# Attention block on one core: the high parts of the odd probability tiles move from GpSimd to ScalarE

### What does this kernel compute?

```python
def _L0_conv_ref(x, gn_gamma, gn_beta, qkv_w, qkv_b, proj_w, proj_b):
    b, c, h, w = x.shape                      # 16, 512, 32, 32
    hd = c // NUM_HEADS                       # 64
    hw = h * w                                # 1024
    xn = group_norm(x, gn_gamma, gn_beta)     # 32 groups
    qkv = jnp.einsum('oc,bchw->bohw', qkv_w, xn) + qkv_b[None, :, None, None]
    q, k, v = jnp.split(qkv, 3, axis=1)
    ...
    scale = 1.0 / np.sqrt(hd)
    attn = jnp.einsum('bhdt,bhds->bhts', q, k) * scale
    attn = jax.nn.softmax(attn, axis=-1)
    h_attn = jnp.einsum('bhts,bhds->bhdt', attn, v).reshape(b, c, h, w)
    h_attn = jnp.einsum('oc,bchw->bohw', proj_w, h_attn) + proj_b[None, :, None, None]
    return x + h_attn
```

### Which lines change?

ScalarE makes the high part of both tiles of a pair: that of the even tile first, then the exponential of the tile two ahead, then the high part of the odd tile, and behind it the rest as before. GpSimd no longer makes high parts. One semaphore that counts all high parts takes the place of two, and VectorE waits on its count.

```diff
-            def low(K, k, highs):
-                dve.wait_ge(s_ph_odd if k % 2 else s_ph_even, highs)
+            def low(K, k):
+                dve.wait_ge(s_ph, K + 1)
...
-            def high_odd(b, k):
-                staged_free(pool, b, k)
-                pool.wait_ge(s_rcp, HALF_STEPS * b + k // 2 + 1)
-                hold(pool)
-                pool.tensor_scalar(ps[:, k % 4, 0, :], prob[:, prob_slot(k), :], rcp[:, k % 4:k % 4 + 1], 1.0,
-                                   ALU.mult, ALU.mult).then_inc(s_ph_odd, 1)
...
                 for k in range(0, STEPS, 2):
                     p = k // 2
-                    high_odd(b, k + 1)
                     if p == 0 and not first:
                         split(b, V, (0, 3), NCH * b - 1, fl[:, 1, :], None, 0, b * 8 + 3, 0)
...
-            def high_even(b, k):
+            def high(b, k):
                 staged_free(act, b, k)
                 act.wait_ge(s_rcp, HALF_STEPS * b + k // 2 + 1)
                 act.activation(ps[:, k % 4, 0, :], prob[:, prob_slot(k), :], ACT.Copy,
-                               scale=rcp[:, k % 4:k % 4 + 1]).then_inc(s_ph_even, 1)
+                               scale=rcp[:, k % 4:k % 4 + 1]).then_inc(s_ph, 1)
...
-                    high_even(b, k)
+                    high(b, k)
                     if more:
                         exp(K + 2, (k + 2) % STEPS, not (first and k == 0))
+                    high(b, k + 1)
                     if p % 2 == 0 and not (first and p < 4):
                         unit, u = unit_at(b, p - 1)
                         out_high(unit, parity(b if p >= 4 else b + 1), u)
                     if more:
                         exp(K + 3, (k + 3) % STEPS)
```

More of the change, by code:

```diff
@@ L128, in attention_block @@
         s_rcp = sem("s_rcp")
-        s_ph_even = sem("s_ph_even")
-        s_ph_odd = sem("s_ph_odd")
+        s_ph = sem("s_ph")
         s_pl = sem("s_pl")
@@ L510, in batch @@
                     dve.wait_ge(s_rcp, pair + 1)
-                    low(K, k, pair + 1)
+                    low(K, k)
                     if p % 2 == 0 and not (first and p < 4):
@@ L514, in batch @@
                         out_low(unit, parity(b if p >= 4 else b + 1), u)
-                    low(K + 1, k + 1, pair + 1)
+                    low(K + 1, k + 1)
                     if norm:
```

### What does the profiler show before the change?

How to read it: one execution, slowest core, us unless ns; L and a number is a source line. 1 busy time by engine, 2 the same in 40 slices (tenths; PEclk the granted TensorE clock), 3 DMA queues, 4 the chain that set the end, 5 groups by cost and what they waited for, 6 DMA issues and landing times.

```text
span 3546.7 us, 77478 instructions
## 1 busy us (share of the span) xinstructions
PE 3068.1 (87%) x26216; PEld 1952.6 (55%) x26216; DVE 3255.7 (92%) x4049; ACT 2302.2 (65%) x3453; POOL 1902.0 (54%) x1543
## 2 busy tenths in 40 slices
PE   4879989888898889988888888888889889898986
PEld 3546555555655556555565555555555565555653
DVE  7999999989999999989999899998999989999884
ACT  4666666766666666666666667666666666666663
POOL 3454655646555464654646456464554646556442
PEclk9999999999999999999999999999999999999998
DMA  2999999999999999999999999999999999999997
GB/s 78 170 172 182 188 187 192 189 179 192 181 193 184 187 193 181 189 177 194 195 182 195 175 194 191 185 188 176 189 183 193 196 175 187 183 197 191 169 198 157
DMA packets 2190349, 648.05 MB, mean 183 GB/s; under 512 B 2138432, under 2 KB 2138432, under 8 KB 2189888
## 3 DMA queue, kind: packets, MB, share of 16 engines
q1 hardware_dynamic: 2189888, 642.42, 99.0%
HBM read 71.84 MB, written 33.55 MB: 30 GB/s over the span
## 4 chain that ended last, share of the span: by engine, by line
DVE 32%; issue 27%; SPq 17%; PE 12%; DMA 7%; ACT 4%; DVEq 0%; ACTq 0%; POOL 0%; POOLq 0%
DVE ps L485 20%; SPq L585 14%; DMA pt<-ps 7%; DVE small L472 5%; PE mix L870 5%; PE acc L900 3%; PE scores L886 3%; DVE part L479 2%; ACT ps L748 2%; DVE on_lo L492 2%; SPq L544 1%; ACT prob L742 1%; SPq L556 1%; PE mix L858 1%; DVE xstat L377 1%
## 5 line engine op out<-in xcount | busy, mean ns | idle before, releaser
L742 ACT ACTIVATE prob<-scores,small 128x1024 f32<-128x1024 f32 x1024 | 1140.7, 1114 | 882.1 <-DVE ps L485 776.5
L485 DVE SCALAR_TENSOR_TENSOR ps<-prob,rcp,ps 128x1024 f16<-128x1024 f32 x1024 | 1685.6, 1666 | 11.4 <-POOL ps L683 6.1
L683 POOL TENSOR_SCALAR ps<-prob,rcp 128x1024 f16<-128x1024 f32 x512 | 577.4, 1128 | 1520.1 <-DVE rcp L481 771.9
L472 DVE TENSOR_REDUCE small<-scores 128x1 f32<-128x1024 f32 x1024 | 1205.4, 1219 | 126.6 <-PE scores L886 125.5
L900 PE MATMUL acc<-pt,v_hi 128*64 128x256 f16 x8192 | 752.9, 285 | 273.9 <-DMA pt<-ps 264.4
L748 ACT ACTIVATE ps<-prob,rcp 128x1024 f16<-128x1024 f32 x512 | 586.8, 1146 | 224.1 <-DVE rcp L481 197.3
L900 PEld LDWEIGHTS acc<-pt,v_hi 128*64 128x64 f16 x8192 | 453.3, 113 | 468.3 <-issue 458.8
L900 PE MATMUL acc<-pt,v_lo 128*64 128x256 f16 x4096 | 608.1, 283 | 0.0
L886 PE MATMUL scores<-k_hi,q_hi 64*128 64x512 f32 x2048 | 467.1, 453 | 124.7 <-ACT prob L742 115.0
L735 ACT ACTIVATE fl<-mix,bias,inv 128x512 f32<-128x512 f32 x505 | 389.0, 770 | 74.7 <-PE mix L870 70.7
L886 PE MATMUL scores<-k_hi,q_lo 64*128 64x512 f32 x2048 | 411.8, 398 | 0.0
(11 more groups left out here) (108 smaller groups left out, 3306.5 us busy)
## 6 DMA issues: line engine op xcount, KB each, us to landing
xs<-in_x SPq DMA_DIRECT2D x128, 256.0 KB, 3.5
hs<-in_x SPq DMA_DIRECT2D x128, 256.0 KB, 3.8
out<-hs SPq DMA_DIRECT2D x128, 256.0 KB, 3.4
pt<-ps SPq DMA_TRANSPOSE x1024, 4.8
pt<-in_L_conv_qkv_w SPq DMA_DIRECT2D x12, 256.0 KB, 2.6
pt<-in_L_conv_proj_w SPq DMA_DIRECT2D x4, 256.0 KB, 2.7
pt<-in_L_conv_gn_gamma SPq DMA_DIRECT2D x1, 256.0 KB, 3.9
pt<-in_L_conv_gn_beta SPq DMA_DIRECT2D x1, 256.0 KB, 4.5
```

What stands on the lines that cost most here:

```text
L472: dve.tensor_reduce(nmax[:, k % 4:k % 4 + 1], scores[:, k % RING, :], AX.X, ALU.max, negate=True).then_inc(s_max, 1)
L485: dve.scalar_tensor_tensor(out=ps[:, k % 4, 1, :], in0=prob[:, prob_slot(k), :], scalar=rcp[:, k % 4:k % 4 + 1], in1=ps[:, k % 4, 0, :], o ...
L683: pool.tensor_scalar(ps[:, k % 4, 0, :], prob[:, prob_slot(k), :], rcp[:, k % 4:k % 4 + 1], 1.0, ALU.mult, ALU.mult).then_inc(s_ph_odd, 1)
L742: act.activation(prob[:, prob_slot(k), :], scores[:, k % RING, :], ACT.Exp, bias=nmax[:, k % 4:k % 4 + 1], scale=1.0, accum_out=sums[:, k ...
```

### How fast was the old version?

| | |
|---|---|
| median of 3 runs | 3554.09 us (3542.61 to 3558.27) |
| the profiled execution | 3548.81 us, its span 3546.7 us |
| mean granted TensorE clock | 0.967 of full |
| TensorE matmuls | busy 3068.1 us, 87% |
| VectorE (DVE) | busy 3255.7 us, 92% |
| ScalarE (ACT) | busy 2302.2 us, 65% |
| GpSimd (POOL) | busy 1902.0 us, 54% |
| DMA | 648.05 MB, mean 183 GB/s |
| chain that ended last | DVE 32%, issue 27%, SPq 17%, PE 12%, DMA 7%, ACT 4% |
| of it by line | DVE low parts (L485) 20%, SP transposes (L585) 14% |

### What did the forecast say?

VectorE, busy 92% of the span, was taken to set the pace. Of perhaps 250 us freed there about 110 were let through: 3554 - 110 = 3444, predicted as 3445 us, range 3365 to 3550.

### Did it help?

The kernel needs nearly the same time, 0.38% less.

| | before | after |
|---|---|---|
| median | 3548.98 us (12 runs) | 3534.88 us (12 runs, 3530.1 to 3558.08) |
| profiled execution, span | 3546.7 us | 3531.3 us |
| VectorE busy | 3255.7 us | 3028.7 us, 86% |
| ScalarE busy | 2302.2 us | 2804.4 us, 79% |
| GpSimd busy | 1902.0 us | 1093.4 us, 31% |

The changed kernel takes 0.9962 of the time before, 95% interval 0.9949 to 0.9975. The medians differ by 14 us, where about 110 us were forecast; 3534.88 us lies inside the stated range of 3365 to 3550 us, near its upper end. The ratio lies within 0.5% of no change, an outcome that was given a chance of 0.11.

What follows compares the result with a forecast made beforehand.

Steps and rivals of the forecast that it cites:

- the low parts are stretched by GpSimd's work, and the change ends that: VectorE's low parts: about 407 us of stretching beside GpSimd's high parts; three pairs in four freed, perhaps 250 us.
- of 250 us freed, 110 reach the time: VectorE's relief: about 110 us let through, since TensorE is busy 3068 us and transposes keep GpSimd waiting 573 us.
- ScalarE has room, at no cost to the sum: ScalarE gains 587 us, making 2889 us, 5.6 us for each of 512 pairs against 6.9 now; its order fits.
- a slip of 0.1 to 0.4 us: ScalarE's second exp in a pair starts later by this much, as the high part ends about 3.7 us after the reciprocal.
- The case for slower: ScalarE's high part, waiting for a transposed slot, delays the second exp: 0.15 us on 512 pairs, 3630 us; chance of slower 0.11.

### Why the forecast had the direction but missed the size

**The outcome and its main cause.** The change made the kernel 0.4% faster, 14 us, although it freed VectorE of 227 us of busy time. The main cause is that the relief met a limit already in reach: the DMA transposes that carry the probability tiles to the product with V. With each transpose cut to half its bytes in both kernels, and every engine's instructions kept, the same change was worth 128 us (3477.85 to 3350.17 us). Most of what was left of the gain was then taken by the work put on ScalarE: a kernel that made no odd high parts at all took 0.9794 of the time before (medians 3486.86 and 3556.09 us on the same chip), so taking them off GpSimd gave 73 us by the ratio, and putting them on ScalarE took about 60 back.

**Step: the low parts are stretched by GpSimd's work, and the change ends that. Right.** They were forecast to be freed of about 250 us, a figure with no working behind it (the low parts' time above their minimum was put at 407 us and three pairs in four were to be freed, which would be 305); their busy time fell by 296 us (1685.6 to 1389.8), their median from 1431 to 1276 ns, at a minimum of 1268 in both kernels. The stretching went both ways. GpSimd's subtraction for K, which reads two tiles from SBUF as the low part does, took at worst 2347 ns before:

```profile
L666 POOL TENSOR_TENSOR k_lo<-fl,k_hi x126: 1262/1272/2347, 99.1 to 3407.7; 128x512 fp32r<-128x512 f32 x126
```

and 1279 ns after, when it no longer meets a low part:

```profile
L665 POOL TENSOR_TENSOR k_lo<-fl,k_hi x126: 1262/1267/1279, 99.4 to 3388.1; 128x512 fp32r<-128x512 f32 x126
```

The maxima, which read PSUM, kept 1219 and 1218 ns. What the step left out is that some collisions only moved: VectorE's operations other than low parts and maxima took 364.7 us before and 433.6 after, so its busy time fell by 227 us and not by 296. The Trainium skill, page "SBUF — State Buffer", section "SBUF: two separate sides", says that a VectorE operation with two SBUF inputs and a GpSimd operation that reads SBUF take a shared pair of ports in turn, the first one for its whole instruction while the other is fully blocked. The traces agree, though not to the last tenth: in one pair before, a subtraction lay 1.03 us over a low part, which took 2.11 us instead of 1.27, 0.84 us more.

**Step: of 250 us freed, 110 reach the time. Wrong; this step failed, and with it the next one.** The prediction saw what stood in the way (TensorE busy 3068 us, GpSimd waiting 573 us for slots that a transpose had to free) but put no number on it. Measured, removing GpSimd's part of the work, which freed VectorE of 301 us, shortened the kernel by 73 us; with half transposes the same removal freed 273 us and shortened it by 268 us. Of the 96 us between the 110 forecast and the 14 measured, about 37 belong to this step and about 60 to the next. A row that stood on the page before and was not used is the DMA share: 99.0% before, 99.6% after, 60.5% in the changed kernel with half transposes. The SyncE queue's 17% of the chain before became 28%. TensorE's busy time, the other suspect, was no limit: with 4096 of its matmuls left out the changed kernel took 3531.58 us.

**Step: ScalarE has room, at no cost to the sum. Wrong: its price was put at nothing.** Its 2889 us of forecast busy time were 2804.4, and it fits the span. But it was allowed a slip of 0.1 to 0.4 us only for the second exponential, and nothing was taken off the sum. The measured price is about 60 us with whole transposes and 140 us with half ones. About half of it is located, in the order of ScalarE's work: the copy out of the accumulator then stood behind the odd high part, so VectorE waited 73.8 us for it, against 11.3 before, and its small statistics operations were longer, one of them seen to run exactly beside a GpSimd subtraction. With that copy put ahead of the odd high part the wait was 15.5 us, those operations were short again (370.5 us for all but low parts and maxima, against 433.6), and the kernel took 3509.16 us, 0.9% less than the change as made. That run does not separate the wait from the longer operations. Where the rest of ScalarE's price arises was not isolated.

**The case for slower.** It was that ScalarE, waiting for a staging slot, would hold back the exponential behind it. ScalarE's high parts waited for transposes 2.0 us in all, 7 times. GpSimd had waited 573 us because it stood at that point early; ScalarE comes to it one exponential later. In one pair before, GpSimd got its slot and began at 1660.80 us, while ScalarE was still busy with that exponential until 1661.49 us, so ScalarE in its new order would have found the slot free. This is a reading of one pair.

**How the steps add up.** VectorE's idle time grew by 212 us (291 to 503): 146 us more for the scores and 63 us more for the accumulator's copy. With 227 us less work and 212 us more idle time, the span fell by 15 us. TensorE stood waiting for transposed tiles 264.4 us before and 266.0 us after, and it works through the product with V that needs them and the scores in one program order. The reading that fits all six runs is that these waits stayed where they were, and that VectorE, done sooner, came to wait for the scores behind them instead of working meanwhile. With half transposes, where TensorE waits 27.7 us for tiles, the same change added only 18 us to VectorE's wait for the scores (93.6 to 111.5) instead of 146. That it is the transfer on the DMA engines and not its issue by SyncE that is full is argued, from the DMA share and from the issue times: an issue took 1.32 us at best for a whole transpose and 1.23 us for a half one, but 2.3 us at the median with whole ones, as if held up behind transfers.

### What carries over to other kernels?

When the busiest engine is relieved, read next how full the DMA engines are: at a share of 99% much of the relief may be swallowed, however the chain is shared out. The share gives a warning and not a size: without any odd high parts the kernel still became 2% faster, at a share of 101.2%. An operation moved to another engine in a fixed order also pushes everything behind it, and its price belongs into the sum; look for whoever waits for the instruction right behind, and put short results that others need ahead of long ones. Test a suspected cap by loosening it in both kernels, before and after: only the difference of the differences says whether it hid the gain.

### What did the runs show of the hardware that was not expected?

- With 4096 fewer matmuls TensorE's granted clock was lower over the span, 0.937 against 0.962, and the projection's matmuls of high by high took 420 ns on average instead of 403. In the changed kernel one place shows a fall close up. TensorE was busy 2.77 us of the 5 us to 1640, with a wait of 2.23 us for a transposed tile; in the next 5 us the granted clock was 0.66 of full on average, a mixture of the 2.4 GHz and the 1.2 GHz level, and the window behind was at full clock again. The timeline has the wait, and the table by windows the clock, with the columns busy us of PE, PEld, DVE, ACT, POOL, then clock, DMA share and GB/s.

```profile
1639.76 0.41 PE L892 MATMUL acc<-pt,v_hi 128*64 128x256 f16 x4 [2.23 <-DMA pt<-ps]
```

```profile
1635.00:1640.00 5.00, 2.77 (x22) 1.54 (x22) 4.71 (x8) 3.96 (x7) 1.87 (x2) 1.00 0.90 198
1640.00:1645.00 5.00, 5.00 (x35) 2.81 (x31) 3.99 (x6) 3.04 (x5) 0.00 (x0) 0.66 1.30 154
1645.00:1650.00 5.00, 5.00 (x46) 3.08 (x45) 2.79 (x3) 3.34 (x5) 1.88 (x2) 1.00 1.13 239
```

  Where transposes were halved and the odd high parts left out, with hardly a wait for tiles, the clock was 0.99.
- With mostly transposes to carry, the 16 DMA engines had a share (the time of all packets over 16 spans, which can pass 100%) of 98.5 to 101.2% at 183 to 185 GB/s, and a transpose of half the bytes landed after 3.2 us instead of 4.8 us (medians). Share times span is 3517 us for 642.42 MB in the changed kernel and 2025 us for 373.98 MB with half transposes. The difference, 1492 us for 268.44 MB, gives an estimate of 180 GB/s for these float16 transposes from SBUF to SBUF.
- The collisions did not all vanish; some moved to VectorE's small statistics. One copy of 128x4 elements took 161 ns at the median before and 1236 ns after, at most of its 16 places. VectorE's operations other than low parts and maxima took 69 us more in all, out of the 296 that the low parts had gained. The two lines of the timeline show one copy: it begins 0.05 us behind GpSimd's subtraction and ends with it. TensorE's wait for the group sums that hang on it grew from 20.9 to 36.1 us.

```profile
1653.66 1.24 DVE L387 COPY xstat<-xstat 128x4 f32<-128x4 f32 x1
```

```profile
1653.61 1.26 POOL L665 TENSOR_TENSOR q_lo<-fl,q_hi 128x512 fp32r<-128x512 f32 x1
```
